# Padding rows of a routed feed-forward stage written ahead of it, and expert outputs kept token by token

### What is the reference?

```python
def _L3_ffn_ref(x, keys, w1, b1, w2, b2, rw, rb):      # E, TOP_K = 16, 4; F = 4 * D = 512
    diff = x[:, :, None, :] - keys
    dist2 = jnp.sum(diff * diff, axis=-1)
    logits = -dist2 + jnp.einsum('bld,ed->ble', x, rw) + rb
    topv, topi = jax.lax.top_k(logits, TOP_K)
    w = jax.nn.softmax(topv, axis=-1)
    hidden = jax.nn.gelu(jnp.einsum('bld,efd->blef', x, w1) + b1, approximate=False)
    exp_out = jnp.einsum('blef,edf->bled', hidden, w2) + b2
    sel = jnp.take_along_axis(exp_out, topi[..., None], axis=2)
    return jnp.sum(w[..., None] * sel, axis=2)

x = x + tanh(g_xattn[0]) * _L0_xattn_ref(_layernorm(x), ctx_1024, ...)
x = x + tanh(g_ffn[0]) * _L0_ffn_ref(_layernorm(x), ...)
...
x = x + tanh(g_xattn[3]) * _L3_xattn_ref(_layernorm(x), ctx_1024, ...)
x = x + tanh(g_ffn[3]) * _L3_ffn_ref(_layernorm(x), ...)
```

### What does the change do?

One padding row (zeros, and NOWHERE as its place) is made at the start on GpSimd. SyncE writes it over all rows of six expert regions and the 128 rows behind the regions, after it has issued the first two context loads of A1, and over the other ten regions after those of A2. The first dispatch waits for all of it, and nothing is written behind the dispatched rows later. `expert_outputs` is indexed by token and then by choice, instead of by choice and then by token, so a chunk's outputs are one stretch of device memory, loaded by one transfer; all eight chunks have room in SBUF and are loaded without a wait between them. VectorE's combining loop is unrolled, and its weights have constant addresses.

```diff
@@ -50,7 +50,7 @@
 
 NT = -(-(TOKENS * TOP3 // P + E3 - 1) // SLOTS3) * SLOTS3
 GROUPS3 = NT // SLOTS3
-PADDED_BY_POOL = 12
+PREFILLED_F0 = 6
 SC = CB * TOP3
 NOWHERE = float(1 << 22)
 EPS = 1e-5
@@ -194,6 +194,8 @@
             return v
 
 
+        padf3 = sb("padf3", [P, ROW3])
+        padu3 = padf3[:, :].bitcast(U32)
         wq0, wkv0 = sb("wq0", [P, P]), sb("wkv0", [P, 2, 4 * D0])
         wkvs0 = sb("wkvs0", [P, KV0])
         wo0, bo0 = sb("wo0", [P, P]), sb("bo0", [P, P])
@@ -300,20 +302,17 @@
 
         fresh()
         w1T3, w2T3 = ar([P, E3, H3]), ar([P, E3, H3])
-        combined = arena[:, 0:2 * TOP3 * W].rearrange("p (s k j d) -> p s k j d", s=2, k=TOP3, j=CB)
+        combined = arena[:, 0:NC * TOP3 * W].rearrange("p (c j k d) -> p c j k d", c=NC, k=TOP3, j=CB)
         w1c3, w2c3, b1c3 = ar([P, 4, H3]), ar([P, 4, H3]), ar([P, 4, K3])
         cum3 = ar([P, 2, E3])
         cnt3, tl3 = ar([P, E3], I32), ar([P, E3])
         tabf3, tab3 = ar([1, 2, NT]), ar([1, 2, NT], I32)
         iota3 = ar([1, NT])
-        ends3 = ar([1, E3], I32)
         at = used[0]
         xt3 = ar([P, SLOTS3, ROW3])
         xtu3 = arena[:, at:used[0]].bitcast(U32).rearrange("p (s d) -> p s d", s=SLOTS3)
         yt3 = ar([P, SLOTS3, P])
         until3 = arena[0:1, at:at + NT * E3].rearrange("p (i e) -> p i e", i=NT)
-        padf3 = ar([P, ROW3])
-        padu3 = arena[:, used[0] - ROW3:used[0]].bitcast(U32)
         b2c3 = tmp
         b2b3 = att[:, 0:2].rearrange("p a s j t -> p (a s j t)")
         h3 = att[:, 2].rearrange("p s k t -> p s (k t)")
@@ -413,6 +412,12 @@
                 for p in range(2):
                     sp.wait_ge(sem("A0_slice"), i * (2 * kA0) + (p * kA0 + 2))
                     load_context(i * 2 + (p + 2), p)
+            def prefill(regions):
+                for e in regions:
+                    sp.dma_start(sent[e * REGION:(e + 1) * REGION, :].rearrange("(n p) d -> p n d", p=P),
+                                 padf3[:, :].unsqueeze(1).to_broadcast([P, REGION // P, ROW3])).then_inc(sem("F3_prefilled"), 16)
+
+            sp.wait_ge(sem("F3_pad_row"), 1)
             for st, before in (("A1", 0), ("A2", NC)):
                 for p in range(2):
                     if st == "A1":
@@ -420,6 +425,11 @@
                     else:
                         sp.wait_ge(sem("A12_v"), before - 1 + p)
                     load_context(p, p)
+                if st == "A1":
+                    sp.dma_start(sent[UNUSED:UNUSED + P, :], padf3[:, :]).then_inc(sem("F3_prefilled"), 16)
+                    prefill(range(PREFILLED_F0))
+                else:
+                    prefill(range(PREFILLED_F0, E3))
                 with sp.Fori(0, NC // 2 - 1) as i:
                     for p in range(2):
                         sp.wait_ge(sem("A12_v"), i * 2 + (p + 1 + before))
@@ -440,12 +450,6 @@
             sp.dma_start(b2b3[:, :], rows(a["L3_ffn_b2"].rearrange("e d -> (e d)"))).then_inc(sem("F3_b2_loaded"), 16)
 
             sp.wait_ge(sem("F3_table"), 1)
-            with sp.Fori(PADDED_BY_POOL, E3) as e:
-                end = sp.value_load(ends3[0:1, bass.ds(e, 1)], min_val=0, max_val=UNUSED - P)
-                sp.dma_start(sent[bass.ds(end, P), :], padf3[:, :]).then_inc(sem("F3_last_padded"), 16)
-
-            sp.wait_ge(sem("F3_padded"), 16 * (PADDED_BY_POOL + 1))
-            sp.wait_ge(sem("F3_last_padded"), 16 * (E3 - PADDED_BY_POOL))
             sp.wait_ge(sem("F3_dispatched"), 16 * SC * NC)
 
             def load_tile(i, s):
@@ -466,24 +470,13 @@
 
             s_out = sem("out_stored")
 
-            def load_outputs(c, p):
-                for k in range(TOP3):
-                    sp.dma_start(combined[:, p, k, :, :], sent_out[bass.ds(c * W + k * TOKENS, W), :].rearrange("(j t) d -> t j d", t=P))\
-                        .then_inc(sem(f"F3_outputs_loaded{p}"), 16)
-
-            def store(c):
+            for c in range(NC):
+                sp.dma_start(combined[:, c, :, :, :].rearrange("t j k d -> t j (k d)"),
+                             sent_out[c * W * TOP3:(c + 1) * W * TOP3, :].rearrange("(j t k) d -> t j (k d)", t=P, k=TOP3))\
+                    .then_inc(sem(f"F3_outputs_loaded{c}"), 16)
+            with sp.Fori(0, NC) as c:
+                sp.wait_ge(s_xdone, c + (NC * STAGE["F3"] + 2))
                 sp.dma_start(out.rearrange("b t d -> t b d")[:, bass.ds(c * CB, CB), :], x[:, bass.ds(c * CB, CB), :]).then_inc(s_out, 16)
-
-            for p in range(2):
-                load_outputs(p, p)
-            with sp.Fori(0, NC // 2 - 1) as i:
-                for p in range(2):
-                    sp.wait_ge(s_xdone, i * 2 + (NC * STAGE["F3"] + p + 2))
-                    load_outputs(i * 2 + (p + 2), p)
-                    store(i * 2 + p)
-            for c in (NC - 2, NC - 1):
-                sp.wait_ge(s_xdone, NC * STAGE["F3"] + c + 2)
-                store(c)
             sp.wait_ge(s_out, 16 * NC)
 
 
@@ -500,6 +493,8 @@
             pl.memset(ones[:, :], 1.0)
             pl.memset(mhalf[:, :], -0.5)
             pl.memset(round3[:, :], ROUND)
+            pl.memset(padf3[:, 0:P], 0.0)
+            pl.memset(padu3[:, P:P + 1], int(NOWHERE)).then_inc(sem("F3_pad_row"), 1)
 
             step(pl.memset(causal[:, :], 0.0))
             step(pl.affine_select(out=causal[:, :], in_=causal[:, :], compare_op=ALU.is_ge, fill=MASKED, base=0,
@@ -595,7 +590,7 @@
 
             stage_start(pl, STAGE["A3"])
 
-            pl.iota(goes3[:, :].rearrange("p (j k) -> p j k", j=CB), pattern=[[P, CB], [TOKENS, TOP3]], base=0, channel_multiplier=1,
+            pl.iota(goes3[:, :].rearrange("p (j k) -> p j k", j=CB), pattern=[[P * TOP3, CB], [1, TOP3]], base=0, channel_multiplier=TOP3,
                     allow_small_or_imprecise_dtypes=True)
             pl.iota(first3[:, :], pattern=[[REGION, E3]], base=0, channel_multiplier=0, allow_small_or_imprecise_dtypes=True)\
                 .then_inc(sem("F3_constants"), 1)
@@ -615,6 +610,7 @@
 
             for n in range(6):
                 power("A3", n)
+            pl.wait_ge(sem("F3_prefilled"), 16 * (E3 + 1))
             with pl.Fori(0, NC - 3) as c:
                 power("A3", c * 2 + 6)
                 power("A3", c * 2 + 7)
@@ -624,16 +620,9 @@
 
 
             stage_start(pl, STAGE["F3"])
-            pl.iota(iota3[:, :], pattern=[[1, NT]], base=0, channel_multiplier=0, allow_small_or_imprecise_dtypes=True)
-            pl.memset(padf3[:, :], 0.0).then_inc(sem("F3_constants"), 1)
+            pl.iota(iota3[:, :], pattern=[[1, NT]], base=0, channel_multiplier=0, allow_small_or_imprecise_dtypes=True)\
+                .then_inc(sem("F3_constants"), 1)
             dispatch(NC - 1)
-
-            pl.wait_ge(sem("F3_table"), 1)
-            s_pad = sem("F3_padded")
-            pl.dma_start(sent[UNUSED:UNUSED + P, :], padf3[:, :]).then_inc(s_pad, 16)
-            with pl.Fori(0, PADDED_BY_POOL) as e:
-                end = pl.value_load(ends3[0:1, bass.ds(e, 1)], min_val=0, max_val=UNUSED - P)
-                pl.dma_start(sent[bass.ds(end, P), :], padf3[:, :]).then_inc(s_pad, 16)
 
             with pl.Fori(0, GROUPS3) as g:
                 for s in range(SLOTS3):
@@ -1568,7 +1557,7 @@
                 if u == 9:
                     dve.wait_ge(sem("F3_rows_free"), c + 1)
                     step(v.tensor_copy(rowsu3[:, :, P:P + 1], goes3[:, :].unsqueeze(2)))
-                    v.tensor_scalar(goes3[:, :], goes3[:, :], float(W), None, ALU.add)
+                    v.tensor_scalar(goes3[:, :], goes3[:, :], float(W * TOP3), None, ALU.add)
 
                     step(v.tensor_tensor(tmp[:, :, :], xr3[:, :, :], xr3[:, :, :], ALU.mult))
                     step(v.tensor_reduce(x23[:, :], tmp[:, :, :], AX, ALU.add))
@@ -2077,7 +2066,6 @@
             for u in (6, 7, 9, 12):
                 routing(NC - 1, u)
             dve.wait_ge(sem("F3_constants"), 2)
-            v.memset(padu3[:, P:P + 1], int(NOWHERE))
 
 
             step(v.tensor_tensor(cum3[:, 0, :], run3[:, :], first3[:, :], ALU.subtract))
@@ -2101,7 +2089,6 @@
             step(v.tensor_reduce(tabf3[:, 1, :], until3[:, :, :], AX, ALU.add))
             step(v.scalar_tensor_tensor(tabf3[:, 1, :], iota3[:, :], float(P), tabf3[:, 1, :], ALU.mult, ALU.add))
             step(v.tensor_scalar(tabf3[:, 1, :], tabf3[:, 1, :], float(UNUSED), None, ALU.min))
-            v.tensor_copy(ends3[:, :], run3[0:1, :])
             v.tensor_copy(tab3[:, :, :], tabf3[:, :, :]).then_inc(sem("F3_table"), 1)
             dve.wait_ge(sem("F3_table"), 1)
 
@@ -2148,22 +2135,15 @@
                 output(n, s, GROUPS3 - 1)
 
 
-            def combine(c, p, i):
-                dve.wait_ge(sem(f"F3_outputs_loaded{p}"), i * (16 * TOP3) + 16 * TOP3)
+            for c in range(NC):
+                dve.wait_ge(sem(f"F3_outputs_loaded{c}"), 16)
                 for k in range(TOP3):
                     for j in range(CB):
```

(11 more changed lines are left out.)

### What did one profiled run look like?

The page is one execution under the profiler, slowest core; times in us unless marked ns, Lnnn a source line. Parts: engine busy times, 40 slices in busy tenths (PEclk is TensorE's granted clock), DMA queues, the critical chain, the costliest instruction groups (busy, mean ns, idle before and its releaser), DMA issues.

```text
span 2056.8 us, 36037 instructions
## 1 busy us (share of the span) xinstructions
PE 1481.5 (72%) x9971; PEld 1144.8 (56%) x9972; DVE 1369.4 (67%) x4284; ACT 948.0 (46%) x1980; POOL 492.5 (24%) x512
## 2 busy tenths in 40 slices
PE   4677777877455476666997979769796606999980
PEld 3454555655233353332675757557576506999980
DVE  3888886888799777995564646546365343666657
ACT  3687884423354541002554535445353104777750
POOL 5435222211000010000003031230311343555540
PEclk9898998998655598887998989889898657999995
DMA  6000000001000010000000000000000152222226
GB/s 152 6 11 5 6 6 1 0 0 31 11 0 0 0 32 10 0 0 0 6 6 27 1 28 14 14 27 1 21 10 13 37 199 56 62 68 64 66 61 188
DMA packets 90387, 63.92 MB, mean 31 GB/s; under 512 B 22041, under 2 KB 83501, under 8 KB 89122
## 3 DMA queue, kind: packets, MB, share of 16 engines
q1 hardware_dynamic: 81154, 44.81, 7.9%
q0 software_dynamic: 9120, 17.73, 2.7%
HBM read 42.43 MB, written 21.11 MB: 31 GB/s over the span
## 4 chain that ended last, share of the span: by engine, by line
PE 40%; issue 21%; DVE 20%; ACT 6%; another core or an unknown queue 6%; POOL 3%; DMA 2%; DVEq 1%; SPq 1%; POOLq 0%; ACTq 0%
PE bank L730 6%; PE bank L1138 5%; PE bank L1130 5%; PE bank L794 4%; PE bank L762 3%; PE bank L841 3%; PE bank L771 3%; DVE arena L2035 2%; ACT arena L1161 2%; DVE nm L1553 2%; PE bank L734 2%; DVE att L1554 1%; ACT att L1163 1%; PE bank L827 1%
## 5 line engine op out<-in xcount | busy, mean ns | idle before, releaser
L1161 ACT ACTIVATE arena<-bank 128x512 f32<-128x512 f32 (+6 forms) x440 | 257.2, 612 | 196.2 <-PE bank L994 62.3
L1553 DVE TENSOR_REDUCE nm<-bank 128x4 f32<-128x512 f32 x264 | 181.2, 686 | 189.6 <-PE bank L762 84.2
L516 POOL TENSOR_TENSOR rstd<-ve,mhalf 128x4 f32<-128x4 f32 x64 | 67.0, 1047 | 715.8 <-DVE ve L1534 715.8
L1163 ACT ACTIVATE att<-att 128x512 f32<-128x512 f32 x272 | 171.5, 630 | 90.1 <-DVE att L1554 80.8
L1471 ACT ACTIVATE att<-bank,arena 128x128 f32<-128x128 f32 x576 | 165.6, 374 | 65.1 <-PE bank L1130 60.5
L1554 DVE TENSOR_TENSOR att<-bank,nm 128x512 f32<-128x512 f32 x264 | 182.6, 692 | 9.1
L794 PEld LDWEIGHTS bank<-arena,att 128*128 128x128 f32 x1024 | 140.5, 202 | 85.1 <-issue 83.9
L611 POOL DMA_INDIRECT dispatched_rows<-arena x128 | 125.8, 983 | 256.9 <-DVE arena L1609 214.1
L642 POOL DMA_INDIRECT expert_outputs<-arena x144 | 144.6, 1005 | 148.1 <-issue 96.7
L771 PE MATMUL bank<-ident,att 128*128 128x128 f32 x1024 | 165.9, 286 | 6.0 <-issue 3.5
L1161 ACT ACTIVATE att<-bank 128x512 f32<-128x512 f32 x136 | 81.2, 597 | 192.6 <-PE bank L771 115.3
(11 more groups left out here) (310 smaller groups left out, 3046.4 us busy)
## 6 DMA issues: line engine op xcount, KB each, us to landing
arena<-dispatched_rows SPq DMA_DIRECT2D x144, 64.5 KB
cxT<-in_ctx SPq DMA_DIRECT2D x32, 256.0 KB
arena<-in_L_ffn_w SPq DMA_DIRECT2D x8, 1024.0 KB, 12.1
arena<-expert_outputs SPq DMA_DIRECT2D x32, 256.0 KB, 4.1
expert_outputs<-arena POOLq DMA_INDIRECT x144
dispatched_rows<-arena POOLq DMA_INDIRECT x128
out_x<-x SPq DMA_DIRECT2D x8, 256.0 KB, 4.9
att<-in_L_ffn_b SPq DMA_DIRECT2D x1, 1024.0 KB, 21.4
```

What stands on the lines that cost most here:

```text
L1161: copy = lambda o, i: nc.scalar.activation(o, i, ACT.Copy)
L1163: exp = lambda o, i: nc.scalar.activation(o, i, ACT.Exp)
L1553: step(v.tensor_reduce(nm[:, slot, :], src, AX, ALU.max))
```

### How long did it take before?

| | before |
|---|---|
| median of 3 runs | 2057.72 us (2052.53 to 2059.03) |
| the profiled execution | 2058.52 us, span 2056.8 us |
| TensorE busy | 1481.5 us (72% of the span) |
| VectorE busy | 1369.4 us (67%) |
| ScalarE busy | 948.0 us (46%) |
| GpSimd busy | 492.5 us (24%) |
| bytes moved by DMA | 63.92 MB, mean 31 GB/s |

### What did the forecast say?

Two stretches of the last feed-forward stage where TensorE stands still, padding and combining, were taken to hold the gain: 2057.7 - 20.9 - 8 + 1 = 2029.8 us, predicted as 2030, range 2021 to 2040.

### Did it help?

Change in run time: -1.7%.

| | before | after |
|---|---|---|
| median | 2058.13 us (2052.53 to 2066.26, 8 runs) | 2023.51 us (2020.85 to 2028.46, 8 runs) |
| ratio, 95% interval | | 0.9834 (0.9817 to 0.9851) |
| the profiled execution | 2058.52 us, span 2056.8 us | 2023.18 us, span 2021.3 us |

The account below looks back on a forecast made before the run.

Parts of the forecast that it names:

- Padding: Last feed-forward stage, between last dispatched row and first tile load: filling regions earlier takes 20.9 us off the path.
- that second check: Before the first tile load: VectorE copies expert weights from 1672.73 us, so weights and table are already there.
- Combining: End of the kernel: with all loads issued at once VectorE sets the end, saving 5 to 11 us, say 8.
- the chunk: VectorE's arithmetic for one of eight chunks in the combining: 4.5 to 5.2 us.
- The lower end: Combining arithmetic per chunk with constant addresses: 4.5 us, given as an estimate.
- the upper one: Combining arithmetic per chunk: 5.2 us, from 5.24 us for one chunk in the kernel before.
- the first landing: Start of the combining: the first chunk's expert outputs land near 2007 us.
- Fills: Early padding writes, 35 MB in two places: 42 to 49 and 70 to 81 us, expected to hide.
- 1 us of cost: Added to the total for transfers that the early padding writes delay: perhaps 1 us.
- 154 us of quiet slices: Each of the two places of the early writes has three profile slices, 154 us, that move almost nothing.
- The strongest way to a slower kernel: Early writes at 64 GB/s delay the next stages' context loads by 51 and 187 us: about 2267 us; slower: 0.05.
- 64 GB/s: Rate of the expert slices, assumed for 516-byte rows in the slower case: the two fills need 205 and 341 us.

### Why was the prediction right, and where its terms were off?

The main cause: two stretches in which TensorE or VectorE waited became shorter, and nothing that was added reached the path. The padding rows had stood alone between the last dispatched row and the first tile load; without them the stretch from the end of A3 (the last cross-attention) to the first tile load fell from 67.8 to 47.1 us. The end of the kernel, from the first load of expert outputs, fell from 55.7 to 45.0 us. With the early padding alone the kernel was 22.2 us faster (18.5 to 25.9), with the new combining alone 11.3 us (7.8 to 15.0), with both 34.6 us (30.7 to 37.7).

1. **Padding, forecast 20.9 us, measured 20.7.** The step was read from the chain: the last padding row landed 20.9 us after the last dispatched row, and VectorE was already copying expert weights, so the weights and the table were no second wait behind the first. What counts is that second check: had the weights landed at 1700 us, 11 of the 20.9 us would have gone to that wait.

2. **Combining, forecast 5 to 11 us, put in at 8, measured 10.7.** The mechanism was right: with all loads issued at once VectorE sets the pace, and it ran for 36.7 us without a wait. The term that was mis-sized is the chunk: 4.5 to 5.2 us were forecast and the middle was used; it took 4.59. The lower end was an estimate with no row behind it, and the upper one counted 0.2 us of the sequencer's work ahead of the chunk's first operation. Eight chunks account for 2.1 of the 2.7 us by which the forecast fell short; the first landing (5.5 us after the first load is issued, forecast about 6) for most of the rest. Of the parts, two were measured by putting one thing back: loads issued only when a chunk is done cost 5.3 us (50.4 instead of 45.0 us); register arithmetic between operations costs 2.7 us (39.4 instead of 36.7 us for the eight chunks, with the old loop begun after all loads had landed). Two are read from traces: the first operation comes 5.5 us after the first load is issued, as one transfer, instead of 6.6 us as four; and VectorE's waits between chunks were 6.4 us in the kernel before, 1.1 us more than the 5.3 us of late loads with one transfer per chunk. Added up, that is 10.2 of 10.7 us. The new layout, which makes one transfer per chunk possible, was not run by itself.

3. **Fills, forecast at 270 to 313 GB/s and 1 us of cost.** This step failed, without effect on the time. The rate was scaled up from the 188 GB/s of a stretch of 512-byte loads and stores with the DMA engines busy to 6 tenths; the fills kept the engines fully busy by the same measure and ran at 160 to 163 GB/s, so they took some 83 and 138 us instead of 42 to 49 and 70 to 81. They were free all the same, since the next context loads came 214 and 205 us after the fills began, where the forecast had counted on 154 us of quiet slices; the stretch that holds both fills grew by 0.1 us. The 1 us was not found. The margin of the second fill is 67 us (662 to 729); the forecast's own figures leave 73 to 84.

4. **The strongest way to a slower kernel** was a fill that overruns its stage. It is real: with 21.8 MB of further fills behind the second one, SyncE was held in the issue of the fills until 753.5 us, the next context load landed behind them, TensorE waited 35.7 us for it, and the kernel took 2057 us. The price was wrong: it came from 64 GB/s and 154 us of room. At the measured 160 GB/s neither fill overruns; and with the measured room of 214 and 205 us even 64 GB/s would have made only the second one overrun, by 136 us (an estimate from these figures). The Trainium skill's page "DMA: Bandwidth & Descriptors", section "Queues, rings and completion order", says that on each DMA engine the descriptors of a queue are consumed in ring order; that run agrees: the load, issued at 753.9 us, had landed at 772.9, just after the fills had ended.

The time of 2023.5 us lies in the lower part of the forecast range (2021 to 2040), and part of that is luck. The traces differ by 35.5 us, the forecast by 27.9: of the 7.6 us between them 2.7 are the combining and 1.0 the cost that was not found, but 4.2 lie in two stretches that no step of the forecast spoke of, 3.3 us in the second half of A3 and 0.9 us in the tiles. The 3.3 us also appear with either part alone: with the combining changed alone, and no fills, that stretch took 272.5 us, with the padding changed alone 272.6, and 276.3 in the one trace of the kernel before; their cause is open. Without them and the 0.9 us the traces give 31.4 us for the two parts, inside the measured interval.

### What carries over to other kernels?

Work whose place is known only late (rows behind each expert's last) can be done early if writing everything is cheap somewhere: 35 MB of writes in idle transfer time replaced 1 MB on the path and saved 20.7 us. Before such a move, find what would be the next wait on the path (here weights and table, already there), and the deadline of the queue that carries the added work, at a rate measured for the same kind of transfer. Where a loop of short operations waits for loads tied to its own progress, give all chunks room and issue every load at once; unrolling to constant addresses was worth 2.7 us in 128 operations.

### What did the runs show of the hardware?

- Rows of 516 bytes went from SBUF to device memory at 160 to 163 GB/s in the changed kernel's trace, and at 175 to 186 in the traces of five other kernels with the same fills; loads of 2,048-byte pieces came in at 338 GB/s. Length and direction differ at once, so neither is shown to be the cause. The Trainium skill's page "DMA: Bandwidth & Descriptors", section "Specifications", puts the smallest transfer for full rate at 512 bytes; the fills' pieces are above that and still ran at about half the loads' rate.
- Issuing a large transfer is not free for the issuing engine: SyncE's sequencer was held for 64.6 us by six fills and for 121.3 us by ten, with a median of 13.5 us for one, which is what its 2.18 MB take at 161 GB/s. With ten more fills behind, a context load that otherwise goes out at 729.0 us could be issued only at 753.9.
- A register instruction of VectorE's sequencer takes 57 ns (median); about one for each operation, where operations follow each other every 0.29 us, cost 0.33 us per chunk of sixteen.
